# A two-layer graph network on one core: scatters started before the flag, zero stores redistributed, one branch for TensorE and ScalarE

**Profile.** One profiled execution on the slowest core, in us unless ns is written; L12 is line 12 of the kernel. 1 busy time (PEld: TensorE's weight loads), 2 busy tenths in 40 slices (PEclk: granted clock), 3 DMA queues, 4 the chain that ended last, 5 costly groups with the idle time before them and its releaser, 6 DMA issues.

```text
span 908.9 us, 19755 instructions
## 1 busy us (share of the span) xinstructions
PE 823.0 (91%) x5447; PEld 618.6 (68%) x5447; DVE 529.5 (58%) x2141; ACT 474.9 (52%) x1903; POOL 426.6 (47%) x431
## 2 busy tenths in 40 slices
PE   5676699999989999888898979998999999999997
PEld 3235488899878988778787868985555556555554
DVE  7988789999879978777777867855000004000002
ACT  1102799999979979777777867862010002000001
POOL 1777767777777777777777777300000000000000
PEclk9855699999989999998888988998999999999999
DMA  8699757476656676655556554465888886888872
GB/s 317 175 358 357 227 154 210 146 197 200 170 160 190 190 184 172 190 175 165 166 165 170 181 152 155 157 217 192 310 305 294 311 310 213 302 311 301 302 262 71
DMA packets 158781, 199.65 MB, mean 220 GB/s; under 512 B 118270, under 2 KB 125357, under 8 KB 152274
## 3 DMA queue, kind: packets, MB, share of 16 engines
q1 hardware_dynamic: 129032, 138.31, 48.2%
q10 hardware_dynamic: 16330, 45.80, 13.7%
q0 software_dynamic: 13312, 14.48, 5.3%
HBM read 118.83 MB, written 78.68 MB: 217 GB/s over the span
## 4 chain that ended last, share of the span: by engine, by line
PE 39%; POOL 24%; issue 15%; DMA 11%; DVE 8%; SPq 3%; POOLq 0%; ACT 0%; DVEq 0%; ACTq 0%
PE acc L986 29%; POOL records L520 24%; DMA records<-stage 6%; DMA stage<-metaX 5%; PE acc L915 1%; PE acc L876 1%; PE acc L792 1%; PE acc L858 1%; DVE arena L1124 1%; PE acc L793 1%; PE acc L920 1%; SPq L358 1%; DVE arena L1063 1%; DVE z_sb L1378 1%; DVE stats L1141 1%
## 5 line engine op out<-in xcount | busy, mean ns | idle before, releaser
L520 POOL DMA_INDIRECT records<-stage x416 | 422.3, 1015 | 149.7 <-issue 119.9
L915 PE MATMUL acc<-ohw,ohd 128*128 128x128 f32 (+1 forms) x1300 | 278.2, 297 | 0.0
L986 PE MATMUL acc<-arena,ohd 128*128 128x447 f32 (+1 forms) x700 | 265.4, 541 | 3.8 <-DVE x_sb L1357 3.8
L676 ACT ACTIVATE arena<-acc 128x256 f32<-128x256 f32 (+1 forms) x625 | 239.4, 383 | 54.2 <-PE acc L920 40.2
L1235 DVE TENSOR_SCALAR ohd<-iotaD,rec 128x128 f32<-128x128 f32 x650 | 203.0, 312 | 82.8 <-PE acc L920 45.0
L920 PE MATMUL acc<-rec,ohs 128*128 128x66 f32 x1300 | 229.6, 260 | 0.0
L986 PEld LDWEIGHTS acc<-arena,ohd 128*128 128x128 f32 x700 | 133.5, 191 | 134.6 <-issue 134.4
L915 PEld LDWEIGHTS acc<-ohw,ohd 128*128 128x128 f32 x1300 | 209.5, 201 | 0.0
L920 PEld LDWEIGHTS acc<-rec,ohs 128*128 128x128 f32 x1300 | 208.0, 202 | 0.3
L630 ACT ACTIVATE ohw<-ohs,rec 128x128 f32<-128x128 f32 x450 | 182.6, 406 | 27.3 <-DVE ohs L1236 27.1
L1236 DVE TENSOR_SCALAR ohs<-iotaF,rec 128x128 f32<-128x128 f32 x650 | 194.8, 300 | 0.3
(11 more groups left out here) (179 smaller groups left out, 448.3 us busy)
## 6 DMA issues: line engine op xcount, KB each, us to landing
arena<-wmat SPq DMA_DIRECT2D x50, 1562.5 KB, 7.1
wmat<-arena ACTq DMA_DIRECT2D x72, 390.5 KB
rec<-records SPq DMA_DIRECT2D x25, 680.0 KB, 4.8
records<-rec SPq DMA_DIRECT2D x19, 884.0 KB, 6.7
stage<-in_edge_attr_dram SPq DMA_DIRECT2D x103, 128.0 KB
wmat<-arena ACTq DMA_DIRECT2D x24, 391.0 KB
records<-stage POOLq DMA_INDIRECT x416
records<-rec ACTq DMA_DIRECT2D x6, 884.0 KB, 8.9
```

The source lines that it names most:

```text
L520: pool.indirect_dma_start(out=records[:, :], out_offset=bass.IndirectOffsetOnAxis(ap=stage[0:n, k, c, REC:ROW].bitcast(I32), axis=0), in_= ...
L676: act.activation(rows[:, par, :, at:at + n], work[j % 2][:, 0:2 * P].rearrange("p (m n) -> p m n", m=2)[:, :, 0:n], ACT.Copy)
L915: pe.matmul(b[:, P:P + n], ohd[:, s, :], ohw[:, s, P - n:P], start=True, stop=(j < TC - 1), skip_group_check=True)
L986: mm = pe.matmul(acc[:, to:to + n], hslot[:, k, :], wslot[:, k, at:at + n], start=first, stop=False, skip_group_check=True)
```

**Timings so far.**

| | before |
|---|---|
| median of three runs | 909.8 us |
| the profiled execution: its own time, span | 910.87 us, 908.9 us |
| busy: PE, DVE, ACT, POOL | 823.0, 529.5, 474.9, 426.6 us |
| 416 scatters on POOL (L520) | 422.3 us busy, 1,015 ns each |
| chain that ended last: PE L986, POOL L520 | 29%, 24% of the span |
| granted TensorE clock, 60 to 80 us; 700 to 800 us | 0.50; 1.00 |

**Task.**

```python
edge_index = stack([src, dst])                   # row = src, col = dst
h = maximum(layernorm(x), 0)
# layer 0
h0  = h @ W_lin + b_lin
msg = h0[col] + (edge_attr @ W_edge + b_edge)
x   = x + relu(segment_sum(msg, row, 3125))
h = maximum(layernorm(x), 0)
# layer 1: two convolutions with self loops of weight 1
def conv(h, W, b):
    deg  = segment_sum(w, row); dinv = where(deg > 0, rsqrt(deg), 0)
    norm = dinv[row] * w * dinv[col]
    return segment_sum(norm[:, None] * (h @ W)[col], row) + b
x = x + conv(relu(conv(h, W1, b1)), W2, b2)
```

**Modification.** GpSimd scatters 128 rows of zeros into an otherwise unused table before its first real scatter, and waits for it. It takes four units instead of three ahead of the flag. Five zero tiles instead of six are stored before the first scatter, sixteen with the refills (mostly one to a refill instead of two), and four by ScalarE during the first four tiles, out of another buffer. The load of x is issued after the first metadata. `If(fast)` in TensorE's and ScalarE's programs is one branch instead of several. VectorE adds the rows of the later groups ahead of their statistics, and SyncE issues the load of tile T-2 ahead of the last refills.

```diff
+        AHEAD_OF_FLAG = FIRST + 1
-        ZFIRST, ZMID, MIDDLE = 6, 15, 8
+        ZFIRST, ZMID, ZLATE, MIDDLE = 5, 13, 21, 10
+        ZERO_AT = 13
+        def zero_more(eng, t):
+            at = records[t * P * TC:(t + 1) * P * TC, :].rearrange("(p j) r -> p (j r)", p=P)
+            eng.dma_start(at.rearrange("p (a r) -> p a r", a=4),
+                          zeros[:, 0:TC * REC // 4].unsqueeze(1).broadcast_to([P, 4, TC * REC // 4])).then_inc(zeros_rest, 16)
         def all_zeroed(eng):
-            eng.wait_ge(zeros_rest, 16 * (T - ZMID))
+            eng.wait_ge(zeros_late, 16 * (ZLATE - ZMID))
...
 (sync, refills ahead of the flag)
-                    for t in range(zeroed, min(T, zeroed + 2)):
-                        zero_tile(sp, t, zeros_mid if t < ZMID else zeros_rest)
-                    zeroed = min(T, zeroed + 2)
+                    for _ in range(2 if k == 0 or n == 0 and k == 1 else 1):
+                        if zeroed < ZLATE:
+                            zero_tile(sp, zeroed, zeros_mid if zeroed < ZMID else zeros_late)
+                            zeroed += 1
 (sync, last refills)
+                    with sp.If(end == n + 1):
+                        load_records(T - 2, (T - 2) % NREC)
                     if n < NSTG:
                         stage_load(UNITS - 1, k, last=(k == NSTG - 1))
-                    with sp.If(end == n + 1):
-                        load_records(T - 2, (T - 2) % NREC)
 (gpsimd)
+            pool.iota(slotI[:, 0, :], [[0, 1]], base=0, channel_multiplier=1).then_inc(warm_rows, 1)
+            pool.wait_ge(zeros_set, 1)
+            pool.wait_ge(warm_rows, 1)
+            pool.indirect_dma_start(
+                out=table[:, :], out_offset=bass.IndirectOffsetOnAxis(ap=slotI[:, 0, :], axis=0),
+                in_=zeros[:, 0:D], in_offset=None).then_inc(warm_done, 16)
+            pool.wait_ge(warm_done, 16)
             pool.wait_ge(zeros_first, 16 * ZFIRST)
             pool.wait_ge(first_meta, 1)
-            for n in range(FIRST):
+            for n in range(AHEAD_OF_FLAG):
...
                 pool.wait_ge(zeros_mid, 16 * (ZMID - ZFIRST))
-                scatter_units(FIRST, MIDDLE)
-                pool.wait_ge(zeros_rest, 16 * (T - ZMID))
+                scatter_units(AHEAD_OF_FLAG, MIDDLE)
+                pool.wait_ge(zeros_late, 16 * (ZLATE - ZMID))
+                pool.wait_ge(zeros_rest, 16 * (T - ZLATE))
                 scatter_units(MIDDLE, UNITS - 1)
 (scalar)
             for t in range(ZFIRST):
                 zero_tile(act, t, zeros_first)
+            act.wait_ge(pads_set, 2)
+            act.wait_ge(first_meta, 1)
             act.dma_start(x_sb[:, 1:T, :], x[NR:N, :].rearrange("(t p) f -> p t f", p=P)).then_inc(x_in, 16)
-            act.wait_ge(pads_set, 2)
...
+                        if isinstance(q, int) and q == 0 and j == ZERO_AT:
+                            zero_more(act, ZLATE + m)
 (scalar and tensor: one branch)
-            for r in range(2):
-                with act.If(fast):
+                for r in range(2):
-            for r in range(1, 3):
-                with pe.If(fast):
+                for r in range(1, 3):
...
+                    for g in range(NB):
+                        pe.wait_ge(sum_copied, (r + 1) * NB + min(NB, ((g + 1) * BANK - OFF - 1) // SHARE + 1))
+                        project(r, g)
 (vector: test of the order for the four units, and the layer norm behind layer 0)
-            link(dve.tensor_reduce(far[:, :], dhiB[:, 0:FIRST * UNIT], mybir.AxisListType.X, ALU.max))
+            link(dve.tensor_reduce(far[:, :], dhiB[:, 0:AHEAD_OF_FLAG * UNIT], mybir.AxisListType.X, ALU.max))
-            for g in range(NB + 2):
-                if g < NB:
-                    dve.wait_ge(proj_done, g + 1)
-                    dve.scalar_tensor_tensor(out=of(x_sb, g), in0=proj(g), scalar=0.0, in1=of(x_sb, g),
-                                             op0=ALU.max, op1=ALU.add).then_inc(rows_done, 1)
-                if 1 <= g <= NB:
-                    stats_of(g - 1)
-                if 2 <= g <= NB + 1:
-                    variances_of(g - 2)
-                if 3 <= g <= 4:
-                    coefs_of(g - 3)
+            add_rows(0)
+            stats_of(0)
+            variances_of(0)
+            for g in range(1, 4):
+                add_rows(g)
+                stats_of(g)
+                variances_of(g)
+            for g in range(4, NB):
+                add_rows(g)
+                if g == 4:
+                    coefs_of(0)
+            for g in range(4, NB):
+                stats_of(g)
+            coefs_of(1)
+            for g in range(4, NB):
+                variances_of(g)
```

More of the change, by code:

```diff
@@ L161, in build_graph_layers @@
         first_meta = sem("first_meta")
+        warm_rows = sem("warm_rows")
+        warm_done = sem("warm_done")
         pads_set = sem("pads_set")
@@ L176, in build_graph_layers @@
         zeros_mid = sem("zeros_mid")
+        zeros_late = sem("zeros_late")
         zeros_rest = sem("zeros_rest")
@@ L264, in build_graph_layers @@
         STORES = 4
+        ZERO_AT = 13
+        assert T == ZLATE + NREC
         LOADS = ((0, 6), (6, TC))
@@ L373, in _ @@
                     stage_meta(n + 1, k)
-                    for t in range(zeroed, min(T, zeroed + 2)):
-                        zero_tile(sp, t, zeros_mid if t < ZMID else zeros_rest)
-                    zeroed = min(T, zeroed + 2)
+                    for _ in range(2 if k == 0 or n == 0 and k == 1 else 1):
+                        if zeroed < ZLATE:
+                            zero_tile(sp, zeroed, zeros_mid if zeroed < ZMID else zeros_late)
+                            zeroed += 1
+            assert zeroed == ZLATE
             sp.wait_ge(pos_ready, 2)
@@ L618, in copy_shares, with root @@
                     act.activation(sumT[:, OFF + at:OFF + at + n], acc[:, to:to + n], ACT.Copy).then_inc(sum_copied, 1)
+            def root(g, n=4):
+                at = bass.ds(g * 4, n)
+                act.wait_ge(ln_var, g + 2)
+                act.activation(std[:, at], std[:, at], ACT.Sqrt).then_inc(ln_std, 1)
             fast = sorted_fits(act)
@@ L716, in _ @@
                 act.sem_inc(sum_copied, 2 * NB)
[L717 to L733, removed]
-            for r in range(2):
-                with act.If(fast):
+                root(0)
+                for r in range(2):
                     def scale_rows(q, c):
@@ L759, in _ @@
                     copy_shares(2 + r)
-                with act.Else():
+            with act.Else():
+                copy_sums(0, edgeT, DX)
+                copy_sums(1, sumT, P)
+                act.wait_ge(deg_safe, 1)
+                act.activation(degpos[:, :], deg[:, :], ACT.Sqrt).then_inc(deg_sqrt, 1)
+                for g in range(NB - 1):
+                    root(g)
+                root(NB - 1, 1)
+                for r in range(2):
                     copy_sums(2 + r, sumT, P)
@@ L996, in _ @@
                     weight_tiles(pe, weigh_tile)
-                with pe.Else():
+                    for g in range(NB):
+                        pe.wait_ge(sum_copied, (r + 1) * NB + min(NB, ((g + 1) * BANK - OFF - 1) // SHARE + 1))
+                        project(r, g)
+            with pe.Else():
+                chunk_sums(0)
+                pe.wait_ge(sum_copied, NB)
+                chunk_sums(1)
+                pe.wait_ge(sum_copied, 2 * NB)
+                for t in range(T):
+                    mm = pe.matmul(acc[:, 7 * BANK + t:7 * BANK + t + 1], edgeT[0:DX, t * P:(t + 1) * P], sel[0:DX, :],
+                                   start=True, stop=True)
+                mm.then_inc(deg_done, 1)
+                pe.wait_ge(weights_in, 16 * 8)
+                pe.wait_ge(bias_sum, 1)
+                for g in range(NB):
+                    project(0, g)
+                for r in range(1, 3):
                     pe.wait_ge(rows_done, r * NB)
@@ L1000, in _ @@
                     chunk_sums(r + 1)
-                for g in range(NB):
-                    pe.wait_ge(sum_copied, (r + 1) * NB + min(NB, ((g + 1) * BANK - OFF - 1) // SHARE + 1))
-                    project(r, g)
+                    for g in range(NB):
+                        pe.wait_ge(sum_copied, (r + 1) * NB + min(NB, ((g + 1) * BANK - OFF - 1) // SHARE + 1))
+                        project(r, g)
         @block.vector
@@ L1352, in coefs_of, with add_rows @@
                                          op0=ALU.mult, op1=ALU.mult).then_inc(coef_ready, 1)
-            for g in range(NB + 2):
-                if g < NB:
-                    dve.wait_ge(proj_done, g + 1)
-                    dve.scalar_tensor_tensor(out=of(x_sb, g), in0=proj(g), scalar=0.0, in1=of(x_sb, g),
-                                             op0=ALU.max, op1=ALU.add).then_inc(rows_done, 1)
-                if 1 <= g <= NB:
-                    stats_of(g - 1)
-                if 2 <= g <= NB + 1:
-                    variances_of(g - 2)
```

(8 more changed lines are left out.)

**Effect.** Change in run time: -0.94%.

The kernel with the change takes 903.1 us (median; 900.8 to 906.3) against 910.4 us of the kernel before in the same comparison; the ratio is 0.9906 with a 95% interval of 0.9884 to 0.9928. It is faster by about 0.9%. The profiled execution took 902.25 us, its span is 899.8 us.

What follows compares the result with a forecast made beforehand. GpSimd's 416 indirect scatters bind up to about 600 us; TensorE's weighing sets the end from 626 us. 3.5 + 1.2 + 1.5 + 3.0 = 9.2 us, perhaps 1.3 more: 909.8 - 10.5 = 899.3 us, between 894.5 and 904.0.

Steps and rivals of the forecast that it cites:

- The bound: Build up to about 600 us: GpSimd's scatters bind, so a stream ending earlier ends the build earlier by as much.
- 3.5 us for the first scatter: GpSimd's first scatter: a scatter of zeros pays its extra length in idle time before 25 us, saving 3.5 us.
- 1.2 us for an earlier start: Before the first scatter: one zeroed tile less and x out of the way give back 1.2 of 1.4 us.
- 1.5 us for the pause at unit four: GpSimd's 2.51 us pause at unit four, from the late refill: refills with fewer zero stores save 1.5 us.
- 3 us for VectorE's order: TensorE's 3.8 us stand behind the projections: row additions ahead of statistics end sooner, saving 3 us.
- under a microsecond for the branches: Merged branches: worth under a microsecond, with no term in the 9.2 us sum.

Runs made afterwards that it cites:

- front part: Kernel after with VectorE's old order and the old branches, keeping the zeros scatter, fourth unit, redistributed zero stores, later x and T-2 load: 909.9 us against 910.9.

**Why the time came out as forecast, though its parts did not.**

**The main cause.** The change is faster because TensorE no longer jumps over the general path between layer 0 and the weighing. Before, it stood 3.8 us at that jump, and its granted clock fell to 0.50 while it stood, which made the first weighing pass 133.95 us long in place of 131.35; with the jump gone both are saved, and with all stages under one branch 0.4 us more at the end of each pass: 7.2 us in the traces, where the medians differ by 7.3 us. The branches merged alone, in the kernel before, took 904.3 us against 910.9 (ratio 0.9935), the jumped-over block left out alone 903.9 against 911.5 (0.9927), and the branch split again at that place in the kernel after 909.3, some 6 us slower than the kernel after (ratio to the kernel before 0.9982, where the whole change has 0.9906). That last run differs from the kernel after in TensorE's program alone. That the stand is spent on fetching the instructions behind the jump is not shown directly, but it fits: in all five traces with a stand one instruction queue moves three packets (0.05 MB) between 616 and 630 us, in the three without it one or none. The Trainium skill, page "Runtime: NRT & Kernel Launch", section "Instruction fetch mechanics", says that a taken branch whose target lies outside the pages held forces a fetch before execution goes on; the runs fit that, with 3.5 to 4.9 us for this jump; that its target had to be fetched is seen in no run.

**The bound.** The forecast took the scatter stream as the bound of the build, and TensorE's waits there (31.9 us between 250 and 600 us) as waits for records. That held: TensorE waits 34.2 us there after the change, and VectorE, which feeds it by way of ScalarE, waits 22.3 us before and 28.1 us after for the load of records (200 to 560 us). But the stream ends only 1.35 us earlier in the two traces. The build ends 3.0 us earlier in them, which lies inside the spread of the traces: with three units ahead of the flag the projections end between 618.3 and 622.4 us in five traces, with four between 619.1 and 621.2 us in three.

**3.5 us for the first scatter, failed.** The first real scatter did fall from 4.41 to 0.96 us, but the forecast carried that lead to the end of the stream. (In two kernels without the scatter of zeros it took 1.15 us as well.) With three units ahead of the flag the 49th scatter, the first behind it, starts at 92.0 to 93.5 us whatever the first one costs. Where the first one was short, GpSimd stood 3.8 to 3.9 us there and started 2.5 to 2.6 us after the flag had been written, at 89.7 to 90.1 us. The zeros scattered ahead and nothing else gave 910.9 us against 910.9. The fourth unit ahead of the flag does carry the lead past it, as the forecast did not say: the 129th scatter starts 5.4 us earlier than before. From there on it melts: the last 288 scatters take 292.2 us in place of 288.2. All three traces with four units ahead show 291.9 to 293.3 us there, all five with three units 288.0 to 289.1. The whole front part alone, without branches and order, gave 909.9 us against 910.9 (ratio 0.9997, 0.9973 to 1.0020).

**Why the later scatters are slower.** It is no waiting, since the gaps between them are the same 0.30 us. The time lies in the scatters that fall on one kind of VectorE's instructions, the additions into `edge_acc`: all 166 scatters over 1.2 us among the last 288 of the eight traces coincide with one, and scatters clear of these additions take 0.97 us on average before and after. Before, 17 of the 288 are such long ones, after 27, at some 0.4 us each: the 4 us. The Trainium skill, page "GPSIMD Engine Reference", section "Specifications", lists GpSimd's interface to the on-chip memory as shared with VectorE, with contention from VectorE's instructions that have two inputs there. The traces agree: these additions have two such inputs. No run moved the additions, and why more of them meet a scatter with four units ahead stays open.

**1.2 us for an earlier start, failed.** One zeroed tile less and x out of the way were to let the first scatter start sooner behind its metadata. It starts at 25.85 us in both traces: the distance shrank from 1.39 to 0.95 us, but the metadata came 0.44 us later (24.90 in place of 24.46 us).

**1.5 us for the pause at unit four, right in size.** The pause ahead of the 65th scatter went from 2.51 to 1.09 us. That the redistributed zero stores did it is not shown: in the kernel before with VectorE's order alone changed, where the stores are the old ones, it was 0.90 us.

**3 us for VectorE's order, failed, and under a microsecond for the branches, failed.** With the row additions ahead of the statistics, TensorE's stand behind the projections was to shrink by 3 us. The forecast read the 3.8 us stand by the engine that the profile names as its releaser, VectorE's last row addition. But each of the first seven weighing matmuls waits for its own group of rows only, and the first group had been added by 610.6 us, 15 us before the weighing started. The additions moved alone gave 910.7 us against 910.9, with a stand of 4.84 us; the branches merged alone removed the stand, although the last addition then ended some 3 us after the weighing had begun. The addition that ended last was only the latest event ahead of TensorE's start. The clock behind the stand, 2.6 us, was not counted.

That the forecast of 899.3 us came within 3.8 us of the 903.1 measured, and inside its range up to 904.0, is luck. It gave some 7.5 us to the front part, which alone shows no gain that can be measured, and 3 us to VectorE's order, which alone shows none either. It gave less than a microsecond to the branches, which alone are worth 6.6 us.

**What to carry to other kernels.**

A stand of one engine at a stage boundary that ends just after some other engine's instruction need not be a wait for it: check whether the code waits for that instruction at all, and whether a jump lies there. An alternative path that is never executed can cost time where the program jumps over it (here 3.5 to 4.9 us past the long block, about 0.4 past the short ones), and more if the clock falls meanwhile; try all stages of the path under one branch. A lead won at the head of a stream is worth only what passes the next gate, here the flag, and is to be read at the stream's end.

**What the runs showed of the hardware.**

The first scatter of GpSimd took 4.41 and 4.23 us in two kernels and 1.15 us in two others with the same GpSimd program; in the four with a scatter of zeros ahead it took 0.95 or 0.96 us. So its length is not a fixed price of the first use. TensorE stood 3.5 to 4.9 us at the jump over one block (five traces), while the jump at the end of a weighing pass showed 0.53 us, against about 0.13 with no jump there. Of GpSimd's scatters 129 to 416, those that touched none of VectorE's additions of two on-chip inputs (128x330) took 0.97 us on average and at most 1.15 us; all 166 that took more than 1.2 us, up to 1.48, fell on such an addition.
